# A recommendation tower in tiles: rounds of w7 begun tile by tile, and row dot products with another VectorE instruction

## The edit

Tile t now begins its round at unit 71 * (t // 2) + 35 * (t % 2), so that units 0 to 34 and the last 36 of 319 carry one tile, and the 248 between carry two that are half a round apart. The five parts of the round are reordered, since two tiles share a block of w7 while they are in different rounds. Tile 1 is gathered partly into the label slots. The order of VectorE's work and of the loads comes from a planner, run when the kernel is built, with assumed costs; all loops are written out. In the dot products of rows `scalar_tensor_tensor` with a sum is replaced by `tensor_tensor_reduce`. Small layers work on one tile instead of two, and the context columns are part of z.

```diff
-PHASE_UNITS = [COARSE, COARSE, 1, COARSE // 3]
-PHASE_AT = [0, COARSE, 2 * COARSE, 2 * COARSE + 1]
+PARTS = [(0, COARSE, 0), (3, 5, 0), (1, COARSE, 0), (2, 1, 0), (3, 5, 5)]
+PART_AT = [0, 30, 35, 65, 66]
+STAGGER = PART_AT[2]
+STARTS = [UNITS * (t // 2) + STAGGER * (t % 2) for t in range(TILES)]
+ENDS = [at + UNITS for at in STARTS]
+TOTAL = ENDS[-1]
...
+def active(u):
+
+    return sorted((t for t in range(TILES) if STARTS[t] <= u < ENDS[t]), key=lambda t: t % 2)
...
+COST = {"dots": 39, "wsums": 46, "slab": 32, "mask": 15, "normalise": 10, "pooled": 10}
+CROSS, UNIT, GATHER, LOAD_W7, LOAD_SLAB = (0, 7, 14), (0, 28, 55), 145, 20, 33
...
+        wanted = max(0, (u - UNITS - 4) * 172 // (TOTAL - UNITS - 7))
...
+def row_of(t, n):
+
+    return lab[:, n, :] if t == 1 and n < LAB_FIELDS else x[:, n, :]
...
-                dve.scalar_tensor_tensor(junk[:, i % JUNK, :], in0, 1.0, in1, ALU.mult, ALU.mult,
+                dve.tensor_tensor_reduce(junk[:, count % JUNK, :], in0, in1, 1.0, 0.0, ALU.mult, ALU.add,
                                          accum_out=out).then_inc(rows_done, 1)
...
-            dve.engine_nop().then_inc(unit_used, CREDIT)
-            for g in range(GROUPS):
-                stage(g)
...
+            take(BEFORE)
+            for u in range(TOTAL):
+                cross(u)
+                take(ITEMS[u])
+            take(TAIL)
...
+            for kind, n in LOADS:
+                if kind == "w7":
+                    if n >= RING:
+                        sp.wait_ge(unit_used, n - RING + 1)
+                    sp.dma_start(w7_sb[:, n % RING, :], w7[n % UNITS]).then_inc(w7_loaded[n % RING], 16)
+                    continue
...
+            for u in range(TOTAL):
+                rows, tiles = rows_of(u), active(u)
+                pe.wait_ge(w7_loaded[u % RING], 16 * (u // RING + 1))
+                for m in range(FINE):
+                    pe.wait_ge(chunk_ready, u * FINE + m + 1)
+                    for t in tiles:
+                        last = pe.matmul(acc[:, t % 3, 0:EMB],
+                                         prod[0:rows, u % RING, m, t % 2 * P:(t % 2 + 1) * P],
+                                         w7_sb[0:rows, u % RING, m * EMB:(m + 1) * EMB],
```

More of the change, by code:

```diff
@@ L78 @@
[L78 to L100, removed]
@@ L103 @@
[L103 to L117, removed]
-CHAIN = 8
-CONSTS = 17
-FINE_COPIES = (FINE + 1) // 2
@@ L149 @@
[L149 to L166, removed]
+CONSTS = 16
@@ new lines, with part_of, part_count, rows_of @@
+FILLS = (FINE + 1) // 2
+CHAIN = 8
+HEAD_ABS = FG
+def active(u):
+    return sorted((t for t in range(TILES) if STARTS[t] <= u < ENDS[t]), key=lambda t: t % 2)
+def part_of(u):
+    return sum(u % UNITS >= at for at in PART_AT) - 1
+def part_count(u):
+    return u // UNITS * len(PARTS) + part_of(u)
+def phase_of(u):
+    phase, _, first = PARTS[part_of(u)]
+    return phase, u % UNITS - PART_AT[part_of(u)] + first
+def rows_of(u):
+    return PHASE_ROWS[phase_of(u)[0]]
+def begins_part(u):
+    return u % UNITS in PART_AT
@@ new lines, in slots_of, with hh_at, gathers, wsums_before @@
+def slots_of(u):
+    slots = [t % 2 for t in active(u)]
+    return slots[0], len(slots)
+def hh_at(t):
+    return t % 2 * 2 + t // 2 % 2
+def gathers(t):
+    return 16 * FG * (t // 2 + 1)
+def wsums_before(t):
+    return t * 2 * FIELDS - (FIELDS if t else 0)
+COST = {"dots": 39, "wsums": 46, "slab": 32, "mask": 15, "normalise": 10, "pooled": 10}
+CROSS, UNIT, GATHER, LOAD_W7, LOAD_SLAB = (0, 7, 14), (0, 28, 55), 145, 20, 33
+FIRST_CROSS, GATHERED = 120, -350
+def pool_items(t):
+    return ([("dots", t, h) for h in range(HALVES)] + [("mask", t, 0), ("normalise", t, 0)]
+            + [("wsums", t, h) for h in range(HALVES)] + [("pooled", t, 0)])
@@ new lines, in plan, with slot_free @@
+def plan():
+    before, items, tail = [], [[] for _ in range(TOTAL)], []
+    pool_ticks, loads = {}, [(0, "w7", u) for u in range(RING)]
+    pool = [item for t in range(1, TILES) for item in pool_items(t)]
+    slabs = [("slab", t, s) for t in range(TILES) for s in range(SLABS)]
+    now = c = npool = abs_tick = mask_at = normalise_at = 0
+    begun, ended = {}, {-1: FIRST_CROSS, -2: 0, -3: 0}
+    landed, weighed, slab_end, slab_ready, switch = {}, {}, [], {}, None
+    gather_end = GATHERED
+    for t, j in [(1, j) for j in range(NFG)] + [(2, 0), (2, 1)]:
+        gather_end += 125
+        landed[t, j] = gather_end + 20
+    def slot_free(n):
+        if switch is not None and n >= switch:
+            if n < switch + X_SLOTS:
+                return weighed[TILES - 1, HALVES - 1]
+            return slab_end[n - END_SLOTS]
+        return slab_end[n - SLOTS] if n >= SLOTS else weighed.get((1, HALVES - 1), 1e9)
+    while c < TOTAL or len(slab_end) < len(slabs):
+        u, nslab, due, held = c - 1, len(slab_end), 1e9, False
+        if c < TOTAL:
+            due = FIRST_CROSS if c < 2 else begun[c - 2] + 0.45 * UNIT[len(active(c - 2))]
+            held = npool < len(pool) and c > STARTS[pool[npool][1]] - 8
+            if now >= due and not held:
+                now = max(now, ended[c - RING]) + CROSS[len(active(c))]
+                begun[c] = max(ended[c - 1], now + 15)
+                ended[c] = begun[c] + UNIT[len(active(c))]
+                if c + RING < TOTAL:
+                    loads.append((ended[c], "w7", c + RING))
+                c += 1
+                continue
+        here = before if c == 0 else items[u] if c < TOTAL else tail
+        item, at = None, 1e9
+        if npool < len(pool):
+            item = kind, t, h = pool[npool]
+            at = landed.get((t, h // 2), 1e9) if kind == "dots" else 0
+            if (kind == "mask" and u < mask_at or kind == "normalise" and u < normalise_at
+                    or kind == "pooled" and t > 1 and u < STARTS[t - 1] - 4):
+                at = due
+        slab, slab_at = None, 1e9
+        if nslab < len(slabs):
+            slab = slabs[nslab]
+            if nslab not in slab_ready and slot_free(nslab) < 1e9:
+                free = slot_free(nslab)
+                loads.append((free, "slab", nslab))
+                slab_ready[nslab] = max(free + 45, slab_ready.get(nslab - 1, 0) + LOAD_SLAB
+                                        + LOAD_W7 * (c < TOTAL))
+            slab_at = slab_ready.get(nslab, 1e9)
+            if c < TOTAL and u < ENDS[slab[1]] + 4:
+                slab_at = max(slab_at, due)
+        wanted = max(0, (u - UNITS - 4) * 172 // (TOTAL - UNITS - 7))
+        urgent = False
+        if item:
+            left = sum(COST[kind] for kind, t, _ in pool[npool:] if t == item[1])
+            urgent = held or left > (STARTS[item[1]] - 9 - u) * (UNIT[2] - CROSS[2]) * 0.8
+        if item and at <= now and (urgent or nslab >= wanted or slab_at > now):
+            pass
+        elif slab and slab_at <= now and (nslab < wanted + 4 or c == TOTAL):
+            item = slab
+        elif not (item and at <= now):
+            now = min(when for when in (1e9 if held else due, at, slab_at) if when > now)
+            continue
+        here.append(item)
+        kind, t, h = item
+        now += COST[kind]
+        if kind == "slab":
+            slab_end.append(now)
+            continue
+        npool += 1
+        assert u <= STARTS[t] - 8, (item, u)
+        if kind == "dots" and h % 2 == 0:
+            for n in range(h // 2 * FG, (h // 2 + 1) * FG):
+                if t > 1 or n >= HEAD_ABS:
+                    abs_tick = max(abs_tick + 1, (u + 1) * FINE)
+                    pool_ticks[abs_tick] = [("abs", t, n)]
+        if kind == "dots" and h == HALVES - 1:
+            pool_ticks.setdefault((u + 1) * FINE + 1, []).append(("exp_scores", t, 0))
+            mask_at = max(u + 1, abs_tick // FINE + 1)
+        if kind == "mask":
+            pool_ticks.setdefault((u + 1) * FINE, []).append(("exp_softmax", t, 0))
+            normalise_at = u + 2
+        if kind == "wsums":
+            weighed[t, h] = now
+            if h % 2 and t + 1 < TILES and (t + 1, h // 2) not in landed:
+                gather_end = max(gather_end, now) + GATHER
+                landed[t + 1, h // 2] = gather_end + 25
+        if kind == "pooled" and t == TILES - 1:
+            switch = (nslab + 2 * SLOTS - 1) // SLOTS * SLOTS
+    loads.sort(key=lambda load: load[0])
+    return before, items, tail, pool_ticks, [load[1:] for load in loads], switch
@@ new lines, with slab_slot @@
+BEFORE, ITEMS, TAIL, POOL_TICKS, LOADS, SWITCH = plan()
+LABELLED = {item[1]: u for u in range(TOTAL) for item in ITEMS[u] if item[::2] == ("slab", SLABS - 1)}
+ROWS_OF = {"dots": HALF, "slab": SLAB}
+ROWS_BEFORE, _rows = {}, JUNK
+for _item in [("dots", 0, h) for h in range(HALVES)] + BEFORE + [i for u in ITEMS for i in u] + TAIL:
+    ROWS_BEFORE[_item] = _rows
+    _rows += ROWS_OF.get(_item[0], 0)
+def slab_slot(n):
+    if n < SWITCH:
+        return n % SLOTS, n // SLOTS + 1
+    turn, slot = divmod(n - SWITCH + SLOTS, END_SLOTS)
```

(250 more changed lines are left out.)

876 lines of the change are left out of this document (271 added, 605 removed).

## The computation

```python
x = stack([tbl_n[ids[:, n]] for n in range(50)], axis=1)      # 1024 x 50 x 300
mask = sign(sum(abs(x), axis=2))
def attn_pool(w_a, b_a, w_b):
    score = exp((x @ w_a + b_a) @ w_b)
    score = where(mask == 0, PAD, score)
    return einsum('bne,bn->be', x, softmax(score, axis=1))
h  = concatenate([attn_pool(w1, b1, w2), attn_pool(w3, b3, w4)], axis=1) @ w5 + b5
f6 = h @ w6 + b6
iu, ju = triu_indices(300, k=1)                               # 44,850 pairs
f7 = (h[:, iu] * h[:, ju] * (v @ v.T)[iu, ju]) @ w7 + b7      # w7: 44,850 x 300
out8 = concatenate([f6, f7], axis=1) @ w8 + b8
z = einsum('bu,bku->bk', out8, label_embedding)               # 1024 x 200 x 300
y = relu(relu(concatenate([z, dense_ctx]) @ top1 + b1) @ top2 + b2) @ top3
```

## Where the time went without the edit

| what | value |
|---|---|
| median of the runs | 2075.9 us |
| span of the profiled execution | 2077.7 us |
| TensorE (PE) matmul busy | 1743.7 us, 84% |
| VectorE (DVE) busy | 1684.6 us, 81% |
| ScalarE (ACT) busy | 975.8 us, 47% |
| GpSimd (POOL) busy | 492.0 us, 24% |
| DMA | 531.53 MB, mean 256 GB/s |
| chain that ended last, by engine | PE 50%, issue 21%, DVE 18%, POOL 5% |

### One profiled run, no edit

The page is one execution under the profiler, slowest core; times in us unless marked ns, Lnnn a source line. Parts: engine busy times, 40 slices in busy tenths (PEclk is TensorE's granted clock), DMA queues, the critical chain, the costliest instruction groups (busy, mean ns, idle before and its releaser), DMA issues.

```text
span 2077.7 us, 33908 instructions
## 1 busy us (share of the span) xinstructions
PE 1743.7 (84%) x7132; PEld 1284.1 (62%) x7132; DVE 1684.6 (81%) x5874; ACT 975.8 (47%) x2810; POOL 492.0 (24%) x456
## 2 busy tenths in 40 slices
PE   2414899999999999899999989999999999997004
PEld 1203577777777776677677766776777777775002
DVE  4957577686838999899979998999668888776894
ACT  1635574566546644565366445653444444531000
POOL 6572724800850066005500570000000000000000
PEclk9657899999999999999999999999999999999555
DMA  7141555744665779488948796767679999997992
GB/s 233 46 116 34 158 187 190 246 155 139 220 201 201 291 288 380 173 312 288 368 165 320 282 360 244 285 223 296 254 286 356 376 356 369 349 359 290 360 363 112
DMA packets 91112, 531.53 MB, mean 256 GB/s; under 512 B 14987, under 2 KB 15257, under 8 KB 65353
## 3 DMA queue, kind: packets, MB, share of 16 engines
q1 hardware_dynamic: 71489, 468.29, 60.7%
q0 software_dynamic: 19456, 61.67, 9.8%
q10 hardware_dynamic: 8, 0.00, 0.0%
HBM read 529.90 MB, written 0.00 MB: 255 GB/s over the span
## 4 chain that ended last, share of the span: by engine, by line
PE 50%; issue 21%; DVE 18%; POOL 5%; DVEq 3%; DMA 2%; ACT 1%; ACTq 0%; POOLq 0%
PE acc L694 42%; DVE junk L438 12%; POOL x L402 5%; DVE qa L487 3%; DVE prod L535 3%; PE coarse L663 2%; DVEq L437 2%; PE acc L846 1%; PE acc L735 1%; DMA lab<-in_labels 1%; POOL columns L384 1%; PE acc L754 1%; DVEq L438 1%; PE acc L795 1%; PE acc L756 1%
## 5 line engine op out<-in xcount | busy, mean ns | idle before, releaser
L694 PE MATMUL acc<-w_sb,prod 128*128 128x300 f32 (+1 forms) x5680 | 1513.5, 420 | 42.2 <-ACT prod L911 40.2
L694 PEld LDWEIGHTS acc<-w_sb,prod 128*128 128x128 f32 (+1 forms) x5680 | 1058.7, 192 | 373.2 <-ACT prod L911 38.7
L911 ACT ACTIVATE prod<-prod,g_all 128x256 f32<-128x256 f32 x1420 | 622.0, 494 | 10.6 <-DVE prod L535 10.5
L535 DVE TENSOR_TENSOR prod<-fine,coarse (+2 forms) x284 | 420.9, 1484 | 208.2 <-PE coarse L663 180.7
L438 DVE SCALAR_TENSOR_TENSOR junk<-lab,out 128x300 f32<-128x300 f32 x1200 | 483.4, 469 | 44.7 <-DMA lab<-in_labels 33.4
L402 POOL DMA_INDIRECT x<-in_tbl,ids_sb x400 | 460.7, 1152 | 120.0 <-issue 117.3
L935 ACT ACTIVATE picked<-hh 128x256 f32 (+4 forms) x284 | 117.2, 413 | 534.8 <-DVE prod L535 533.4
L438 DVE SCALAR_TENSOR_TENSOR junk<-x,score_u 128x300 f32<-128x300 f32 x800 | 322.3, 473 | 33.3 <-DMA x<-in_tbl,ids_sb 28.8
L487 DVE SCALAR_TENSOR_TENSOR qa<-x,ex,qa 128x300 f32<-128x300 f32 x668 | 300.1, 523 | 0.0
L438 DVE SCALAR_TENSOR_TENSOR junk<-x,out 128x300 f32<-128x300 f32 x400 | 156.9, 466 | 30.9 <-ACT out L1035 22.9
L384 POOL TENSOR_TENSOR columns<-columns 128x1 f32<-128x1 f32 x43 | 26.1, 608 | 597.9 <-DVE qa L487 538.7
(11 more groups left out here) (84 smaller groups left out, 553.8 us busy)
## 6 DMA issues: line engine op xcount, KB each, us to landing
w_sb<-in_w SPq DMA_DIRECT2D x284, 750.0 KB, 4.6
lab<-in_labels SPq DMA_DIRECT2D x150, 1200.0 KB, 7.6
x<-in_labels SPq DMA_DIRECT2D x50, 1200.0 KB, 8.5
x<-in_tbl,ids_sb POOLq DMA_INDIRECT x400, 4.2
prod<-in_v_i SPq DMA_DIRECT2D x1, 710.0 KB
prod<-in_v_j SPq DMA_DIRECT2D x1, 710.0 KB
w_sb<-in_w SPq DMA_DIRECT2D x1, 703.1 KB
top_sb<-in_top SPq DMA_DIRECT2D x1, 512.0 KB
```

Source lines behind the costliest of these rows:

```text
L535: dve.tensor_tensor(out.rearrange("p o m b -> p (o m) b"), fines.rearrange("p o m b -> p (o m) b"), window, ALU.mult).then_inc(cross_ready, 1)
L694: last = pe.matmul(acc[g % 2][:, t, 0:EMB], prod[0:rows, slot, m, t * P:(t + 1) * P], w7_sb[0:rows, slot, m * EMB:(m + 1) * EMB], start=fi ...
L911: act.activation(prod[:, slot, m, :], prod[:, slot, m, :], ACT.Copy, scale=g_all[:, bass.ds(u * FINE + m, 1)]).then_inc(chunk_ready, 1)
```

## Expected

The bound was taken to change by stretch: VectorE to 250 us, then two-tile units for 1414 us, loads for 245 us to 1909 us, and 15 us of top layers; forecast 1925 us, 8 chances in 10 for 1865 to 1990 us.

## Timing with the edit

Run time went down by 6.3%.

The changed kernel takes 1944.3 us (median of 4 runs, 1942.2 to 1946.7) beside 2077.1 us for the one before (median of 4 runs as well). The ratio is 0.937, 95% interval 0.935 to 0.939. It is 133 us faster. In what follows, a single unit is one that carries one tile, and a pair is a unit that carries two.

What follows compares the result with a forecast made beforehand.

Steps and rivals of the forecast that it cites:

- w7 begins near 130 us: Head of the kernel: tile 0 starts alone, 99 us of gathering leave the head, so w7 begins near 130 us.
- The first 35 single units (with one tile each) take 120 us, set by VectorE's pooling of tile 1, where TensorE alone would need 95: First one-tile stretch: VectorE's dots, weighted sums and 35 half-size products of tile 1 take 120 us, ending at 250 us.
- 248 units with two tiles at 5.7 us, 1414 us: Middle: 5.7 us a unit, taken between 5.4 with a light VectorE and 5.9 with a loaded one; ends at 1664 us.
- No gain from the row instruction: Row dot products: no gain granted, as an old row already passes in 0.41 us in the tail.
- The last 36 units and the labels behind take 245 us, set by 89 MB at 363 GB/s: End of w7 and label rows: 27.6 + 61.4 MB still to load at 363 GB/s take 245 us, to 1909 us.
- 15 us of top layers: Very end: the top layers of one or two tiles add 15 us.

## Review

### Why the prediction was right, and where its steps missed

The forecast was 1925 us with a range of 1865 to 1990; 1944.3 us were measured. The main cause is the one that it named: with one tile begun alone, half a round ahead of its neighbour, TensorE starts w7 102 us earlier (131.7 in place of 233.4 us), and behind the last w7 matmul 128 us are left in place of 203. With the distance between the two tiles cut from 35 to 20 units the kernel took 1966.1 us, 22 us of the gain given back: with fewer units of tile 0 to do while tile 1 is pooled, TensorE waited 55 us in the first single units in place of 26. A kernel without any stagger but with the new order of VectorE's work was not run, so how much of the shorter tail and of the smoother middle that order would bring by itself is not shown; the earlier start of w7 is read from the traces, where tile 1's last gather landed at 170.6 us ahead of all w7 work before. With the old row instruction put back it took 1947.0 us, so that part of the change is worth nothing that can be measured.

- **w7 begins near 130 us**, since the gather of the second tile leaves the head: 131.7 us. Right.
- **The first 35 single units (with one tile each) take 120 us, set by VectorE's pooling of tile 1, where TensorE alone would need 95**: they took 131, and the reason was half of it. With tile 1's weighted sums at half width it was pooled 9 us earlier, but the kernel took 1944.7 us, because TensorE then waited for w7. One tile at a time loads a block of w7 for half the matmuls, and beside the gathers DMA moved 303 GB/s at 88% busy in this stretch. With the loads of units 3 to 34 cut to a fifth, and nothing else, the kernel took 1941.6 us, and with both 1932.4 us. The prediction priced this stretch by one engine; it needed the loads too. Its 95 us for TensorE were too few as well: TensorE was busy for 114 us, at a mean granted clock of 0.93. This is 13 us of the miss (pairs begin at 263, not 250 us).
- **248 units with two tiles at 5.7 us, 1414 us**: 5.71 us, 1417 us. The pace lies between that of a light and a loaded VectorE before, as assumed. The step did not say that this is itself a gain: in equal w7 work the middle takes 1417 us against 1450, and TensorE's waits fall from 40 to 9 us. VectorE's share goes from 86% to 91% of the stretch, but evenly: before it was 95% in the two middle rounds and 68 to 78% around them. A plan for a stagger of 20 units had the same pace (5.73 us), so it does not matter whether the tiles stand 20 or 35 units apart. That the even pace is the plan's work is argued, not shown, as the plan alone, without a stagger, was not run.
- **No gain from the row instruction**: right. With the old instruction put back the kernel took 1947.0 us, and its 1056 label rows keep VectorE busy for 425.0 us, against 424.8 us with the new one. The 0.41 us a row, from 145 us for 353 rows, held 8.0 us of idle time that stands in the same line of the profile; without it a row takes 0.39 us, as after.
- **The last 36 units and the labels behind take 245 us, set by 89 MB at 363 GB/s**: the last label row is done at 1931.5 us, 251.5 us behind the pairs; from 1680 to 1932 us 86 MB pass at 342 GB/s. The size was nearly right, and that was luck, as the mechanism was only half of it. By that step 22 MB less would bring 22/0.363 = 61 us; with only a fifth of each of the last 36 blocks loaded the kernel took 1925.3 us, 19 us less. DMA makes TensorE wait 22 us in the last single units, where 369 GB/s pass. Behind the last w7 matmul the limit is VectorE, which does some 290 rows one after the other without a pause, 0.39 us each: with the lighter loads this part took 127.3 us in place of 128.3. Two limits in a row gave about the same sum as the one that was assumed. The Trainium skill, "DMA: Bandwidth & Descriptors", section "Specifications", names about 358 GB/s as a core's part of the HBM and 435 GB/s as the ceiling of the fabric. This trace agrees with the second, which it stays below: the two slices of 5 us from 1800 to 1810 us moved 421 and 419 GB/s, above the first figure.
- **15 us of top layers**: from 1931.5 to 1944.9 us, 13.4 us.

The misses, 13 + 3 + 6.5 - 1.6 us, are the 21 us between the sum of the terms (250 + 1414 + 245 + 15 = 1924 us) and the span of 1944.9 us.

### What to carry to other kernels

Work that is gathered and prepared ahead of the first big stretch, or drained behind the last, is paid at the size of the group: start with half a group, and end with half, even if the shared weights are loaded more often for it (27 MB more here, +40 us at the end against 65 and 75 us won). But a unit with half the matmuls per loaded block is a different stretch with another limit: price its loads and its side engine together, since here shorter VectorE work alone brought nothing, lighter loads alone 3 us, and both together 12. And before hoping for a fused instruction, compare its records with what it replaces, the read of its sum included.

### What the runs showed of the hardware

- The fused multiply-and-sum appears in the trace as a custom instruction of VectorE of 465 to 467 ns for 128x300 float32, followed by a read of the accumulator of 77 to 83 ns; `scalar_tensor_tensor` with a sum takes 468 to 474 ns and a read of 85 ns. In sequence either costs about 0.39 us a row, less than the records say, as each starts before the one ahead of it has ended (in the tail after, rows of 0.47 us start every 0.39 us).
- A product of half the columns is not half the price: 815 ns for 128x640 float32 against 1480 ns for 128x1280, which makes 35 + 36 single units dearer on VectorE than the pairs that they replace by an estimated 71 x (0.815 - 0.74) = 5 us.
- In the tail the granted clock of TensorE is 0.54 of full speed in the mean, 0.50 (1.2 GHz) in the window from 1840 to 1930 us, where TensorE is 10% busy; it was 1.00 (2.4 GHz) in the windows of the pairs and of the last single units. The tail's top layers, 13.4 us, run at the low level (0.50 from 1930 us to the end): 16 matmul instructions of one layer took 3.79 us there and 1.79 us in the round, by the chain that ended last.
